# Prologue of an attention-and-experts kernel in halves of x, with stacks in column halves

## What was changed

x of batch 0 is loaded, measured and normalised in two halves, and each half goes on to its transposes, q and k by itself. The constants that q and k need go ahead on ScalarE's queue, the others on SP's, and all 8 blocks of `adj` are loaded without waits into `probs`, with constants ahead of them. VectorE makes the edges and now also `cap`, which ScalarE made before, and the low parts of the first half of q and k; GpSimd makes those of the second half. The stacks of batch 0 are copied in column halves (64 KB each), 64 copies in place of 32: first half of k on GpSimd's queue, the rest on SP's. x of batch 1 is loaded behind the first half of q's stack and ahead of the later ones. TensorE waits for the second half of the keys at unit 4 and of the queries at unit 8. The bodies of the later batches are as before.

```diff
@@ -157,12 +158,7 @@
         x_v = a["x"].rearrange("b (t p) d -> b p t d", p=P)
         adj_v = a["adjT"].rearrange("(j p) n -> j p n", p=P)
 
-        def plane(buf, n):
-
-            flat = buf[:, :, :].rearrange("p t d -> p (t d)")
-            return flat[:, n * N:(n + 1) * N].rearrange("p (t d) -> p t d", t=T)
-
-        adj_buf = [plane(buf, 0).bitcast(I32) for buf in xy]
+        edges = probs[:, :, :, :].rearrange("p r h n -> p (r h n)").rearrange("p (j n) -> p j n", j=NC)
 
         first_rows, second_rows = blanked
         tile_no, tile_base, lower, slot0 = (dst for dst, _ in weights["table"][:4])
...
@@ -242,28 +237,47 @@
         def keys_stacked(b, par):
 
             if isinstance(b, int) and b == 0:
-                return ((first_high, 128), (first_low, 128))
-            return ((stacked[par], 256 * (turn(b, par) + par)),)
+                return tuple((done, 64 * H) for done in first_stacked.values())
+            return ((stacked[par], 64 * H * (turn(b, par) + par)),)
 
         block = ctx.enter_context(nc.Block())
 
-        CONST_SP = [(ident, "ident"), (w_q, "WqT"), (w_k, "WkT"), (b_q, "bq"), (b_k, "bk"), (full[:, 0, 0:P], "earlier"),
-                    (w_v, "WvT"), (b_v, "bv"), (b_o, "bo")]
-        CONST_ACT = [(w_o, "WoT"), (w_g, "Wg"), (gamma, "gamma"), (beta, "beta")]
+        CONST_FIRST = [(ident, "ident"), (w_q, "WqT"), (w_k, "WkT"), (b_q, "bq"), (b_k, "bk")]
+        CONST_REST = [(w_v, "WvT"), (b_v, "bv"), (b_o, "bo"), (ynT[:, 0:P], "earlier"),
+                      (w_o, "WoT"), (w_g, "Wg"), (gamma, "gamma"), (beta, "beta")]
         CONST_LATE = [(b_g, "bg"), (iota_e, "iota"), (token_no, "token_no"), (fill, "slot0")]
-        assert len(CONST_SP) + len(CONST_ACT) == CONSTS
-
-        def stack(queue, par, which, b, rows=range(4), done=None):
+        assert len(CONST_REST) == CONSTS
+
+        def stack(queue, par, which, parts, cols, done, rows=range(4)):
 
             stacks, order = ((q_stack, Q_PARTS), (k_stack, K_PARTS))[which]
-            parts = k_part0 if which and isinstance(b, int) and b == 0 else [p[:, :] for p in part]
-            queue.wait_ge(qk_high, 4 * b + 2 * which + 2)
-            queue.wait_ge(qk_low, 4 * b + 2 * which + 2)
             for row in rows:
                 for h in range(H):
-                    queue.dma_start(stacks[par][DH * row:DH * (row + 1), h, :].bitcast(F32),
-                                 parts[order[row]][DH * h:DH * (h + 1), :].bitcast(F32))\
-                        .then_inc(done or (stacked[par] if which else q_copied), 16)
+                    queue.dma_start(stacks[par][DH * row:DH * (row + 1), h, cols].bitcast(F32),
+                                    parts[order[row]][DH * h:DH * (h + 1), cols].bitcast(F32)).then_inc(done, 16)
+
+        def stack_first(queue, which, half):
+
+            parts = k_part0 if which else [p[:, :] for p in part]
+            cols, order = slice(half * NQ, (half + 1) * NQ), (Q_PARTS, K_PARTS)[which]
+            for side, made in ((0, qk_high), (1, qk_low)):
+                queue.wait_ge(made, first_turn(which, half) + 1)
+                stack(queue, 0, which, parts, cols, first_stacked[which, half], [r for r in range(4) if order[r] == side])
+
+        def first_turn(which, half):
+
+            return 2 * half + which
+
+        def load_adj(queue, j):
+
+            queue.dma_start(edges[:, j, :].bitcast(I32), adj_v[j]).then_inc(adj_in[j], 16)
+
+        def first_low(eng, which, half):
+
+            high, lo = k_part0 if which else part
+            eng.wait_ge(qk_high, first_turn(which, half) + 1)
+            cols = slice(half * NQ, (half + 1) * NQ)
+            eng.tensor_tensor(lo[:, cols], full[:, which, :], high[:, cols].bitcast(F32), ALU.subtract).then_inc(qk_low, 1)
 
 
         @block.sync
...
@@ -274,31 +288,35 @@
             def load_res(b):
                 sp.dma_start(x_res[:, :, :], x_v[b]).then_inc(res_loaded, 16)
 
-            def load_adj(j):
-                sp.wait_ge(adj_hot, j - 1)
-                sp.dma_start(adj_buf[j % 2], adj_v[j].rearrange("p (t d) -> p t d", t=T)).then_inc(adj_in[j % 2], 16)
-
-            load_x(0)
-            for dst, name in CONST_SP:
+            def stack_next(b, par):
+                parts = [p[:, :] for p in part]
+                for which in range(2):
+                    sp.wait_ge(qk_high, 4 * b + 2 * which + 2)
+                    sp.wait_ge(qk_low, 4 * b + 2 * which + 2)
+                    stack(sp, par, which, parts, slice(0, N), stacked[par] if which else q_copied)
+
+            for half in range(2):
+                t = slice(4 * half, 4 * half + 4)
+                sp.dma_start(x_in[:, t, :], x_v[0][:, t, :]).then_inc(x_first[half], 16)
+            for dst, name in CONST_REST:
                 sp.dma_start(dst[:], a[name]).then_inc(const_in, 16)
-            for j in range(2, NC):
-                load_adj(j)
+            for j in range(NC // 2, NC):
+                load_adj(sp, j)
+            for dst, name in CONST_LATE:
+                sp.dma_start(dst[:], a[name]).then_inc(late_in, 16)
+            stack_first(sp, 0, 0)
             sp.wait_ge(xn_ready, 2)
             load_x(1)
-            stack(sp, 0, 0, 0)
-            stack(sp, 0, 1, 0, (0, 1), first_high)
-            for dst, name in CONST_LATE:
-                sp.dma_start(dst[:], a[name]).then_inc(late_in, 16)
-
+            stack_first(sp, 1, 1)
+            stack_first(sp, 0, 1)
+            load_res(0)
             blank_rows(sp, a, first_rows + second_rows, EX * CAP, EX - 1, tail_blank)
-            load_res(0)
 
             def body(b, par, first=False, last=False):
                 if not last:
                     if not first:
                         sp.wait_ge(scores_ready, SLOTS * b)
-                    stack(sp, 1 - par, 0, b + 1)
-                    stack(sp, 1 - par, 1, b + 1)
+                    stack_next(b + 1, 1 - par)
                 if not first:
                     sp.wait_ge(x2_ready, 2 * b)
                     load_res(b)
...
@@ -406,6 +424,11 @@
             def scores(b, par, u, hp):
                 half, j = divmod(u, NC)
                 slot = 2 * u + hp
+                if isinstance(b, int) and b == 0 and hp == 0:
+                    if u == 0:
+                        pe.wait_ge(qk_taken, 4)
+                    for needed in {0: [(0, 0), (1, 0)], NC // 2: [(1, 1)], NC: [(0, 1)]}.get(u, []):
+                        pe.wait_ge(first_stacked[needed], 64 * H)
                 if not (isinstance(b, int) and b == 0 and slot < 2):
                     pe.wait_ge(clipped, SLOTS * b + slot - 1)
                 for n in range(2):
...
@@ -452,9 +475,10 @@
 
             def body(b, par, first=False, last=False, tail=False):
                 if not tail:
-                    pe.wait_ge(q_copied, 256 * (b + 1))
-                    for done, count in keys_stacked(b, par):
-                        pe.wait_ge(done, count)
+                    if not first:
+                        pe.wait_ge(q_copied, 64 * H * b)
+                        for done, count in keys_stacked(b, par):
+                            pe.wait_ge(done, count)
                     pe.wait_ge(v_taken, 2 * b + 2)
                 for s in range(UNITS):
                     bb, u = before(b, s, 2)
...
@@ -481,10 +505,13 @@
                     if s % GROUP == 3 and lagged(b, s, 7, first, tail):
                         transpose_ctx(*before(b, s, 7))
 
+            pe.wait_ge(first_in, 16 * len(CONST_FIRST))
+            for half in range(2):
+                for kind in ("xT", "q", "k"):
+                    piece(kind, half, 0, 0, start_bank(kind, half))
             pe.wait_ge(const_in, CONSTS * 16)
-            for kind in ("xT", "q", "k", "v"):
-                for half in range(2):
-                    piece(kind, half, 0, 0, start_bank(kind, half))
+            for half in range(2):
+                piece("v", half, 0, 0, start_bank("v", half))
             pe.wait_ge(place_ready, 1)
             bodies(pe, body)
             pe.wait_ge(gate_taken, B + 1)
...
@@ -510,7 +537,17 @@
                     act.wait_ge(denT_ready, NG * b + group)
                 act.activation(den_sb[:, :], ps_d[:, :], ACT.Copy).then_inc(den_taken, 1)
 
-            def take(kind, half, b, ps_x=ps_x, part=part, parts_copied=()):
+            def first_take(which, half):
+                cols, n, bias = slice(half * NQ, (half + 1) * NQ), first_turn(which, half), (b_q, b_k)[which]
+                act.wait_ge(qk_ready, n + 1)
+                if half:
+                    act.wait_ge(qk_low, n - 1)
+                act.activation(full[:, which, :], start_bank("qk"[which], half)[:, :], ACT.Identity, bias=bias[:, :],
+                               scale=1.0 if which else SCALE).then_inc(qk_taken, 1)
+                act.wait_ge(qk_taken, n + 1)
+                act.activation((k_part0 if which else part)[0][:, cols], full[:, which, :], ACT.Copy).then_inc(qk_high, 1)
+
```

(111 more changed lines are left out.)

## What the kernel has to compute

```python
def layer(x, adj, ...):                      # x [8, 1024, 128] f32, adj [1024, 1024] int32
    xn = layernorm(x)                        # no gamma, beta
    q, k, v = (xn @ W.T + b for each)        # split into 4 heads of 32
    s = clip(q @ k.T / sqrt(32), -10, 10)    # per batch and head, [1024, 1024]
    s = where(adj == 0, -10, s)
    ctx = softmax(s) @ v
    out = layernorm((ctx @ Wo.T + bo) + xn) * gamma + beta
    x = x + out
    y = layernorm(x)                         # then 8 experts, the 2 best by gate y @ Wg + bg
    return x + sum over 2 experts of w_e * (gelu(y @ W1[e] + b1[e]) @ W2[e] + b2[e])
```

## The kernel as it stood

| What | Value |
|---|---|
| Time, median of 3 runs | 1027.8 us (1027.61 to 1027.86) |
| The profiled execution's own time | 1031.25 us |
| Its span | 1029.2 us |
| TensorE busy | 853.9 us (83%) |
| VectorE busy | 722.3 us (70%) |
| ScalarE busy | 647.2 us (63%) |
| GpSimd busy | 610.0 us (59%) |
| First score matmul starts | 57.60 us |
| First clip of VectorE starts | 58.90 us |

### One profiled run, no edit

The page is one execution under the profiler, slowest core; times in us unless marked ns, Lnnn a source line. Parts: engine busy times, 40 slices in busy tenths (PEclk is TensorE's granted clock), DMA queues, the critical chain, the costliest instruction groups (busy, mean ns, idle before and its releaser), DMA issues. The chain is left out here.

```text
span 1029.2 us, 23280 instructions
## 1 busy us (share of the span) xinstructions
PE 853.9 (83%) x6326; PEld 560.7 (54%) x6326; DVE 722.3 (70%) x1891; ACT 647.2 (63%) x1306; POOL 610.0 (59%) x635
## 2 busy tenths in 40 slices
PE   2169999989889889789889899863199999899996
PEld 1024445434435434334344443342199999899996
DVE  2157888798698698598788778852466777576764
ACT  3358698677677777767768756721065566556653
POOL 2303375358668658747857857677554555465554
PEclk9669999999999999999999999975599999999999
DMA  5863303404404404402411420251454343333331
GB/s 168 204 136 82 83 22 83 103 27 116 126 22 121 126 22 121 128 23 73 121 56 50 130 69 32 72 172 56 124 131 125 104 110 89 97 103 110 97 110 34
DMA packets 82127, 97.14 MB, mean 94 GB/s; under 512 B 14639, under 2 KB 65466, under 8 KB 82000
## 3 DMA queue, kind: packets, MB, share of 16 engines
q1 hardware_dynamic: 70512, 71.66, 27.6%
q0 software_dynamic: 10048, 22.18, 6.7%
q10 hardware_dynamic: 1440, 1.78, 0.6%
HBM read 40.90 MB, written 25.98 MB: 65 GB/s over the span
## 5 line engine op out<-in xcount | busy, mean ns | idle before, releaser
L648 DVE SCALAR_TENSOR_TENSOR probs<-ps_s,cap 128x1024 f32<-128x1024 f32 x256 | 304.3, 1214 | 70.6 <-PE ps_s L413 46.6
L499 ACT ACTIVATE probs<-probs 128x1024 f32<-128x1024 f32 x256 | 262.5, 1052 | 69.7 <-DVE probs L648 68.5
L1157 ACT ACTIVATE hidT<-ps_h,b_now 128x128 f32<-128x128 f32 x568 | 162.3, 369 | 111.8 <-PE ps_h L1117 70.7
L413 PE MATMUL ps_s<-q_stack,k_stack 128*128 128x512 f32 x512 | 168.1, 445 | 49.8 <-DMA k_stack<-ctx_n 28.5
L896 POOL TENSOR_TENSOR ctx_n<-ctx_n,prod 128x512 f32<-128x512 f32 x112 | 145.1, 1295 | 44.6 <-DVE prod L670 40.1
L1117 PE MATMUL ps_h<-xT,w_now 128*128 128x128 f32 x1136 | 151.8, 277 | 3.8 <-DVE xT L1176 3.8
L1127 PE MATMUL ps_y<-probs,hidT 128*128 x1136 | 151.2, 276 | 0.1
L1117 PEld LDWEIGHTS ps_h<-xT,w_now 128*128 128x128 f32 x1136 | 139.8, 194 | 4.0 <-DVE xT L1176 4.0
L423 PE MATMUL ps_c<-probs,v_sb 128*32 128x512 f32 x1024 | 141.3, 625 | 0.5 <-ACT ctx_sb L505 0.5
L432 PE MATMUL ps_d<-probs,place 128*32 128x512 f32 x1024 | 135.2, 600 | 7.1 <-ACT den_sb L511 7.1
L1127 PEld LDWEIGHTS ps_y<-probs,hidT 128*128 128x128 f32 x1136 | 138.7, 193 | 0.7 <-issue 0.6
(11 more groups left out here) (136 smaller groups left out, 1034.8 us busy)
## 6 DMA issues: line engine op xcount, KB each, us to landing
q_stack<-part SPq DMA_DIRECT2D x128, 128.0 KB
k_stack<-part SPq DMA_DIRECT2D x112, 128.0 KB
rows<-sorted_scratch SPq DMA_DIRECT2D x71, 129.0 KB, 2.1
rows<-sorted_scratch SPq DMA_DIRECT2D x71, 65.0 KB, 1.9
rows<-mid_scratch SPq DMA_DIRECT2D x71, 64.0 KB, 2.2
x_in<-x_dram SPq DMA_DIRECT2D x8, 512.0 KB, 4.0
x_res<-x_dram SPq DMA_DIRECT2D x8, 512.0 KB, 5.1
xy<-adjT_dram SPq DMA_DIRECT2D x6, 512.0 KB, 4.1
```

The source lines that it names most:

```text
L413: last = pe.matmul(ps_s[hp][:, n, :], k_stack[par][:, h, j * P:(j + 1) * P], q_stack[par][:, h, half * NQ:(half + 1) * NQ], start=True, st ...
L499: act.activation(buf, buf, ACT.Exp).then_inc(probs_ready, 1)
L648: dve.scalar_tensor_tensor(out=probs[:, u % RING, 2 * hp:2 * hp + 2, :], in0=ps_s[hp][:, :, :], scalar=-CLIP, in1=c, op0=ALU.max, op1=ALU. ...
L1157: act.activation(hidT[:, n % 2, m, :], ps_h[n % 2][m // 2][:, m % 2 * P:m % 2 * P + P], ACT.Gelu, bias=b1_now[:, n % 4, m:m + 1]).then_inc ...
```

## Forecast, written ahead of the run

The prediction took the start to bound the kernel: first clip at 34 or so, 25 us earlier than 58.90, less about 1 us for loads now in batch 0, taken as 24.5 us, so 1003 us, range 996 to 1010.

## Measured

Change in run time: -2.4%.

The changed kernel takes 1006.4 us (1004.9 to 1009.2, 4 runs) against 1027.7 us before (medians, 21.3 us less); the ratio on record is 0.976 (95% interval 0.974 to 0.979), the quotient of the two medians 0.979. A later set of runs gave a ratio of 0.978 (0.975 to 0.981), with medians of 1008.8 and 1030.3 us, again 0.979. So the kernel is 21 to 24 us faster. The profiled execution took 1005.89 us, with a span of 1004.0 us, against 1031.25 and 1029.2 before.

The account below looks back on a forecast made before the run.

Parts of the forecast that it names:

- The start bounds the kernel, and what it saves comes through: Prologue of batch 0: TensorE waits 28.45 us for the last stack copy; later batches are engine-bound, so the saving reaches the end.
- Its rival: Batch 0: 64 copies cost per copy, body 0 stalls at units 4 and 8; about 1031 us; chance of slower 0.03.
- the blanks and the residual's load: These now fall into batch 0; about 1 us taken off the gain for that.
- The chain from x: Prologue: statistics at about 4 to 5 us, half's normalisation to k about 9, first-half q and k ready near 18.
- The race between bytes and VectorE: Before the first score: bytes 33 us against VectorE 31 to 34 us; first clip at 34 or so.
- 33 us by bytes: Start of the scores: adj, x, constants, first-half stacks and x of batch 1, 8.1 MB at 246 GB/s.
- The term for VectorE: From 18 us, eight edges at 0.69 and caps at 0.7 to 1.06, 11 to 14 us, then v's 1.4.
- The load of the next x: x of batch 1, counted as 0.5 MB among the bytes before the start of the scores.
- the 24.5 it went by: Whole kernel: total gain of 24.5 us, after about 1 us off for loads in batch 0, giving 1003 us.

## Review

### Why the prediction was right, and the sizes in it that were off

**The main cause.** The kernel is faster because the first score of batch 0 starts 23.5 us earlier (34.08 in place of 57.60 us), and all later work moves with it: the last batch's statistics come 24.0 us earlier, the profiled span is 25.2 us shorter, and the timed runs take 21.3 us less by their medians (24 us by the ratio of 0.976). Before, from 30 to 57 us the DMA engines were full and the others nearly idle, since TensorE waited for all copies of the first stacks. Two parts of the change were taken out, each by itself. With TensorE made to wait for all column halves again, the first score stood at 47.58 us and the kernel took 15 us more (ratio 0.992 to the kernel before). With the first statistics put behind the constants again, the first score stood at 44.12 us and the kernel took 9 us more (0.986). So both are needed. That their shifts, 13.5 and 10.0 us, add up to the 23.5 is chance: the second run starts the statistics 2.1 us later than the kernel before did, and no run takes out both or any of the other parts (x in halves, `adj` without waits, `cap` on VectorE), so the 23.5 us can't be shared out among the parts.

**The start bounds the kernel, and what it saves comes through.** So the prediction had it, and this is right. Its rival was that the 64 copies cost the sync engine's queue per copy and not per byte, and that the first batch stalls at its units 4 and 8 for as long as the prologue saved (1031 us). The first half of it came true: 16 copies took 10.15 us to issue, about 0.6 us each, and 48 of them in a row kept that queue busy from 14.75 to 46.07 us. The stall did not come: the changed kernel took 1006.4 us, and no score of the first batch waited for a second-half copy. All were in by about 47.6 us (so in the run that waited for them), and unit 4 started at 50.77. The two later starts of 13.5 and 10.0 us cost 15 and 9 us, so a late start was not given back either. The prediction took off 1 us for the blanks and the residual's load in batch 0; from the first clip to the first product of context and reciprocal denominator on VectorE it was 30.8 us before and 31.5 after, 0.7 us more, but that these loads are the reason is not shown.

**The chain from x.** Forecast: statistics at 4 to 5 us, q and k of the first half ready near 18. Measured: 4.19 and 17.1. From normalisation to the last high part of k of one half, about 9 us was forecast and 8.7 measured (7.63 to 16.37). Right.

**The race between bytes and VectorE.** Forecast: 33 us by bytes, 31 to 34 us by VectorE, first clip at about 34. Measured: 35.38. Both limits were as close as said: in one trace the first score (34.08) was released by v on VectorE, in another of the same kernel (34.56) by the last copy of q's stack. But neither is right in its parts. The bytes were taken at one rate, 246 GB/s, which the kernel before had in its first 10 us; the changed kernel moved 354 GB/s from 10 to 20 us, when `adj` was landing, and 229 from 20 to 30 us, when the copies of the stacks ran, with the DMA engines full in both. By 30 us that makes 8.0 MB, near the 8.1 of the forecast, so the 33 us came out well by an average of two unlike rates.

**Where a size was off.** The term for VectorE was 11 to 14 us for eight edges and eight caps, with ScalarE's 1.06 us as the upper price of a cap. Measured, it was 15.6 us (17.01 to 32.65), and for a reason that was not in the sum. A cap by itself took 0.69 us on VectorE, which makes 16 x 0.60 us from start to start, 9.6 us; but the last edge took 1.76 us, and one of the last caps 5.53 us beside three operations of GpSimd that ran back to back from 26.71 to 31.49. With two of those operations moved to VectorE and the third made to wait, the last edge and every cap took 0.69 us, and the first score started at 31.23 us (32.81 in a second trace), now released by a copy. There the first clip came at 32.53 and 34.11 us, so this hold is what put the clip 1.4 us behind the forecast. That v was ready at 34.0 us, the upper end of 31 to 34, is luck: the work started 1 us earlier than forecast and took 9.7 us undisturbed where 11 to 14 stood in the sum, and the hold, 5.9 us over the edge and the cap and priced at nothing, made up for it.

The Trainium skill, page "SBUF — State Buffer", section "Who interferes with whom", says that VectorE's `tensor_scalar` in a two-port mode and a GpSimd instruction take an exclusive lock on a shared pair of ports, and that the second one blocks fully until the first has finished. The trace agrees that VectorE stood while GpSimd worked, with two differences: the cap was held through three GpSimd instructions (1.27, 1.27 and 2.34 us), not one, and finished 0.56 us behind the last; and by the records it had started first, at 26.52 us against 26.71. That the lock is the cause is the page's account; the runs show the hold and that it goes when GpSimd is quiet.

**The load of the next x.** The prediction only counted its bytes. Its place matters too: with the load behind the later stacks, VectorE waited 12.0 us for it in the first unit of batch 0, and the kernel took 11 us more (ratio 0.988), though the first clip had not moved.

**The time itself.** 1003 us was forecast and 1006.4 measured, inside the range. By the prediction's own terms it should have been 1004: 58.90 less 34 is 24.9 us, less 1 is 23.9, not the 24.5 it went by. The first clip explains 1.4 us of the difference; the rest can't be placed, since executions of one and the same kernel lay between 1002.3 and 1014.2 us.

### What to carry to other kernels

When a prologue ends in a wait for many copies while all engines idle, ask which part of the data the first unit of work reads, wait for that alone, and hang the other waits on the units that first read the rest; then feed those copies from a chain in the same halves. Check what the earlier start will want next (here the x of the following batch) and put that load ahead of copies that nobody yet waits for. Count those copies as well: 48 of them on one queue took 31 us to issue here. When two engines' work is moved to close the gap, look at the exact microseconds in which VectorE and GpSimd run side by side: one 0.69 us operation can become 5.5 us there.

### What the runs showed of the hardware that was not expected

**VectorE held by GpSimd over several instructions.** The cap above is the case: 0.69 us alone, 5.53 us with three GpSimd operations back to back. The last two caps took the same 6.13 us together in all five traces in which GpSimd ran them there, one of them 10 us later. Issuing copies from GpSimd did not do it by itself: with the three operations gone from there, eight edges and seven caps beside that issue took 0.69 us each. Why the last edge was long as well (1.76 us, up to 26.59), before the first of the three is recorded (26.71), is not shown.

**A copy of half the bytes takes the same time to issue.** On the sync engine's queue, 16 copies of 128 KB before and 32 of 64 KB after (least/median/most ns of one issue, first and last start in us):

```profile
L264 SPq DMA_DIRECT2D q_stack<-part x16: 575/602/2081, 30.7 to 43.8; - x16
L256 SPq DMA_DIRECT2D q_stack<-part x32: 577/591/646, 14.8 to 45.5; - x32
```

The median is 0.60 and 0.59 us. So twice as many copies take longer to issue, though no wait stands between them: the sync engine issued 24 in 18.8 us before (30.68 to 49.48) and 48, with one load of x among them, in 31.3 us after (14.75 to 46.07). From 34 to 46 us the DMA engines were busy for only 0.43 to 0.46 of the time; the issue was the limit there. All copies were in 26.9 us after the first one's issue before (57.60), and, in the run whose TensorE waited for all of them, 32.8 us after it (47.58).

**The granted clock scatters by more than a few microseconds at the start can show.** Six timed executions of the changed kernel in one set had a mean granted clock from 0.929 (1014.2 us) to 0.952 (1002.3 us). Over the 600 us from the first score on, the windows of two traces of the same kernel show where it lies (first trace, then second):

```profile
34.00:634.00 600.00, 539.03 (x3682) 261.68 (x3682) 485.06 (x1000) 446.08 (x672) 383.82 (x402) 0.98 0.32 83
```

```profile
34.00:634.00 600.00, 539.83 (x3651) 261.69 (x3652) 479.91 (x988) 442.30 (x668) 379.08 (x397) 0.96 0.32 82
```

With TensorE busy alike (539 and 540 us), the mean granted clock was 0.98 in the first and 0.96 in the second: by these means it stood at its lower level (1.2 in place of 2.4 GHz) for about 24 and 48 of the 600 us. The second window records 31 fewer matmuls and 12 fewer operations of VectorE; a few records of matmuls can be missing. A gain of 3 us at the start can't be read from so few executions.
